# Embedding selection by one-hots: ids turned to fp32 and shifted in place, one-hots compared with constants

### What does this kernel compute?

```python
e = jnp.stack([tbl_0[ids[:, 0]], ..., tbl_25[ids[:, 25]]], axis=1)          # 2048 x 26 x 128
combined = jnp.concatenate([dense[:, None, :], e], axis=1)                  # F = 27
interactions = jnp.einsum('bfd,bgd->bfg', combined, combined)
iu, ju = jnp.triu_indices(27, k=1)
z = jnp.concatenate([dense, interactions[:, iu, ju]], axis=1)
h = jnp.concatenate([z, dense], axis=1)
h = jnp.maximum(h @ W_top1 + b_top1, 0.0)                                   # 607 -> 512
h = jnp.maximum(h @ W_top2 + b_top2, 0.0)                                   # 512 -> 256
y = h @ W_top3                                                              # 256 -> 1
```

### What was edited?

The ids of a load are turned to fp32 in place, with the first row number of the partition (8p) subtracted, one instruction for the early load and one for the late one, each followed by a wait for its end. The comparisons then read fp32 and compare with the constants 0 to 7.

```diff
+        ids_f = ids_sb[:, :, :].bitcast(F32)
...
+        ids_shifted = sem("ids_shifted")
...
             def make_onehot(i, n, first):
                 k, h = n // 2, n % 2
                 if h == 0 and k in (0, EARLY):
-                    dve.wait_ge(ids_in[k // EARLY], (i + 1) * DMA)
+                    late = k // EARLY
+                    k0, k1 = (EARLY, NS) if late else (0, EARLY)
+                    dve.wait_ge(ids_in[late], (i + 1) * DMA)
+                    dve.tensor_scalar(ids_f[:, k0:k1, :], ids_sb[:, k0:k1, :], row_ids_f[:, 0:1], None,
+                                      ALU.subtract).then_inc(ids_shifted, 1)
+                    dve.wait_ge(ids_shifted, 2 * i + late + 1)
                 if not (first and n < PARTS):
                     dve.wait_ge(onehot_used, i * (2 * NS) + n + 1 - PARTS)
                 for c in range(VH):
-                    ins = dve.tensor_scalar(onehot[:, n % PARTS, c, :], ids_sb[:, k, :],
-                                            row_ids_f[:, h * VH + c:h * VH + c + 1], None, ALU.is_equal)
+                    ins = dve.tensor_scalar(onehot[:, n % PARTS, c, :], ids_f[:, k, :],
+                                            float(h * VH + c), None, ALU.is_equal)
                 ins.then_inc(onehot_ready, 1)
```

### What did one profiled run look like?

One profiled execution on the slowest core, in us unless ns is written; L12 is line 12 of the kernel. 1 busy time (PEld: TensorE's weight loads), 2 busy tenths in 40 slices (PEclk: granted clock), 3 DMA queues, 4 the chain that ended last, 5 costly groups with the idle time before them and its releaser, 6 DMA issues.

```text
span 422.7 us, 14777 instructions
## 1 busy us (share of the span) xinstructions
PE 331.7 (78%) x6144; PEld 308.0 (73%) x6144; DVE 242.2 (57%) x702; ACT 179.9 (43%) x255; POOL 266.7 (63%) x279
## 2 busy tenths in 40 slices
PE   0342747589768997999799988996689968997776
PEld 0342647489658995899589967995489958996775
DVE  1234768559588793579357945792447835751221
ACT  2013445237433663366326642662136632663224
POOL 6727711777777777777777777777777577770000
PEclk9955888969967998999889999998869999999899
DMA  4553434747655454356534753466255243420220
GB/s 105 134 124 123 151 106 133 114 109 188 163 117 117 109 106 110 96 116 122 107 86 122 125 113 82 123 126 112 66 135 113 57 102 94 118 54 9 56 53 2
DMA packets 51801, 44.37 MB, mean 105 GB/s; under 512 B 31676, under 2 KB 45532, under 8 KB 51744
## 3 DMA queue, kind: packets, MB, share of 16 engines
q0 software_dynamic: 8704, 17.84, 23.3%
q1 hardware_dynamic: 43040, 25.64, 22.2%
HBM read 37.48 MB, written 5.98 MB: 103 GB/s over the span
## 4 chain that ended last, share of the span: by engine, by line
PE 62%; DMA 13%; issue 10%; SPq 7%; ACT 3%; POOL 2%; DVE 1%; POOLq 0%; ACTq 0%
PE select_ps L614 26%; PE gram_ps L645 14%; DMA stage<-in_tbl 7%; PE turn_ps L630 7%; PE mlp_ps L660 6%; SPq L222 4%; PE mlp_ps L674 4%; POOL rows_sb L335 2%; PE mlp_ps L662 2%; DMA rows_sb<-in_tbl,idx 2%; DMA stage<-in_w 2%; PE mlp_ps L682 2%; ACT xt L366 1%; DMA z_dram<-gram_sb 1%; SPq L232 1%
## 5 line engine op out<-in xcount | busy, mean ns | idle before, releaser
L335 POOL DMA_INDIRECT rows_sb<-in_tbl,idx x272 | 265.9, 978 | 113.1 <-issue 78.6
L614 PE MATMUL select_ps<-onehot,tab_hi 125*128 125x256 f32 x576 | 155.8, 304 | 45.8 <-DVE onehot L475 41.0
L475 DVE TENSOR_SCALAR onehot<-ids_sb,row_ids_f 125x256 fp32r<-125x256 int32 x576 | 176.2, 377 | 13.0 <-PE select_ps L614 8.4
L614 PEld LDWEIGHTS select_ps<-onehot,tab_hi 125*128 125x128 f32 x576 | 118.2, 205 | 48.8 <-issue 47.0
L614 PE MATMUL select_ps<-onehot,tab_lo 125*128 125x256 f32 x576 | 150.9, 296 | 0.0
L614 PEld LDWEIGHTS select_ps<-onehot,tab_lo 125*128 125x128 f32 x576 | 118.5, 206 | 0.0
L366 ACT COPY xt<-turn_ps 128x512 f32<-128x512 f32 (+1 forms) x80 | 92.1, 1174 | 46.4 <-PE turn_ps L630 46.4
L355 ACT COPY xt<-select_ps 128x256 f32<-128x256 f32 x72 | 49.5, 688 | 110.7 <-PE select_ps L614 109.9
L645 PE MATMUL gram_ps<-xt 128*27 128x27 f32 x4096 | 59.8, 202 | 36.6 <-issue 28.2
L645 PEld LDWEIGHTS gram_ps<-xt 128*27 128x27 f32 x4096 | 50.2, 113 | 49.2 <-issue 41.1
L486 DVE COPY gram_sb<-gram_ps 128x432 f32<-128x432 f32 x32 | 19.4, 606 | 85.7 <-PE gram_ps L645 85.5
(11 more groups left out here) (77 smaller groups left out, 247.1 us busy)
## 6 DMA issues: line engine op xcount, KB each, us to landing
ids_sb<-in_ids_cols SPq DMA_DIRECT2D x8, 750.0 KB
z_dram<-gram_sb SPq DMA_DIRECT2D x32, 182.2 KB
stage<-in_tbl SPq DMA_DIRECT2D x9, 500.0 KB
rows_sb<-in_tbl,idx POOLq DMA_INDIRECT x272, 3.6
ids_sb<-in_ids_cols SPq DMA_DIRECT2D x8, 375.0 KB
late<-z_dram SPq DMA_DIRECT2D x24, 104.0 KB
rows_sb<-in_dense SPq DMA_DIRECT2D x16, 64.0 KB
stage<-in_w SPq DMA_DIRECT2D x3, 234.0 KB
```

Source lines behind the costliest of these rows:

```text
L335: gp.indirect_dma_start(out=rows_sb[:, a, f, :], out_offset=None, in_=gathered_tables[f - 1], in_offset=bass.IndirectOffsetOnAxis(ap=idx[: ...
L475: ins = dve.tensor_scalar(onehot[:, n % PARTS, c, :], ids_sb[:, k, :], row_ids_f[:, h * VH + c:h * VH + c + 1], None, ALU.is_equal)
L614: mm = pe.matmul(select_ps[:, k % 2, 0:COLS], tab[:, k, c0:c0 + D], onehot[:, n % PARTS, c, :], start=(c0 == 0 and tab is tab_hi), stop=(c ...
```

### How long did it take before?

| what | value |
|---|---|
| time, median of three runs (lowest, highest) | 430.66 us (423.88, 431.54) |
| span of the profiled execution (its first to its last instruction; the record has no other time of it) | 422.7 us |
| mean granted TensorE clock | 0.903 |
| busy: PE, PEld, DVE, ACT, POOL | 331.7, 308.0, 242.2, 179.9, 266.7 us |
| windows of 45 us from 110 to 380 us: PE busy | 36.84, 41.67, 42.04, 41.92, 35.88, 40.71 us |
| the same windows: DVE busy | 33.21, 30.14, 29.19, 28.55, 24.74, 25.73 us |
| the chain of waits: PE; DMA; issue; SPq; DVE | 62%; 13%; 10%; 7%; 1% |
| its largest line: PE select_ps L614 | 26% |
| PE, first selection of the turn that begins in the middle of the span (chain of waits) | starts at 216.81 us |

### What did the forecast say?

TensorE was taken to bound the kernel, so VectorE's net 21 to 29 us less hardly counted; steady turns unchanged, first turn 1 us lost to 3 us gained, took the median 430.66 us to 428.5 us, range 421 to 433 us.

### Faster or slower?

New time over old: 1.0121, so slower.

The changed kernel took 432.89 us (median of 4 runs, 432.16 to 433.19). The kernel before, beside it, took 431.10 us (423.88 to 434.02). Runs that lie over 1.5% above the fastest of the same kernel are left out of the ratio, which is 1.0121 with a 95% interval of 1.0071 to 1.0171: slower by 1.2%. The medians of the four runs alone lie 1.8 us apart, 0.4%: the kernel before scatters by 10 us and the changed one by 1 us. On the third chip of the experiments, with more runs, the ratio was 1.0143 (1.0086 to 1.0201).

The account below looks back on a forecast made before the run.

Parts of the forecast that it names:

- What bounds the kernel: From 110 to 380 us TensorE was taken as the bound, busy 36 to 42 us of every 45, VectorE 25 to 33.
- the steady turns: Turns after the first: claimed unchanged, since VectorE's idle time and TensorE's some 10 us of ready work absorb the subtractions.
- The subtractions: Two a turn on VectorE, over 768 and 1,536 elements: 0.6 and 1.0 us, or 0.9 and 1.7 us at tensor_tensor's slope.
- VectorE's saving: 576 comparisons from 377 to 305 ns: 41 us in all; less the subtractions, 21 to 29 us net, hardly any on the path.
- The first turn: Eight parts' first comparisons each 0.1 to 0.3 us sooner, less 2.6 us of subtractions: between 1 us lost and 3 us gained.
- TensorE's waits for one-hots: 41.0 us in eight waits, taken to lie in the first turn, each shortened only by a few tenths of a microsecond.
- The way to the other side: VectorE's work in the first two turns, bound to GpSimd's gathers, frees them by over 2%, ending at 419 us; chance 0.12.

### Why was the prediction wrong?

The prediction was 428.5 us, some 2 us less than before, in a range of 421 to 433 us. The measured 432.89 us lies just inside the range, but the change went the other way: slower by 1.2%. That the range held is luck; the mechanism was wrong.

**What bounds the kernel.** The prediction said that TensorE bounds it and that the steady turns, those after the first, stay as they are. This step failed: it put the change's effect there at nothing and left GpSimd out. GpSimd sits on the same limit. A gather, GpSimd's instruction that fetches rows of a table, takes 0.94 us, and 0.30 us pass before the next (1.25 us from start to start), so the 34 gathers of a turn need 42.5 us, and the middle turns of before last 43 us. The page of before had this, in GpSimd's 272 gathers of 978 ns and in its row of busy tenths:

```profile
POOL 6727711777777777777777777777777577770000
```

From the eighth slice to the end of the gathers all but one stand at 7 tenths, because a gap follows each gather; such an engine is full and not idle a quarter of the time. The prediction took VectorE's and TensorE's numbers and never added up GpSimd's. In the changed kernel the gathers took 13.0 us more in all, TensorE waited 12.7 us for gathered rows instead of 3.0 us, and the profiled execution was 8.6 us longer; by the means of more runs the change cost 5.4 us. TensorE was a limit too, as the prediction said: relieved of two gathers a turn, 17.5 us in all, the kernel before gained only 1.6 us.

**The main cause.** Comparisons without a column operand (the row numbers read per partition, which the change replaced by constants) lengthen the gathers, and these pace the turns. With a constant the comparisons came at 0.22 us, and 77 of 90 gathers beside them took over 1.0 us; with a column at 0.30 us, and 8 of 133 did. With the column put back into the changed kernel, at 381 ns a comparison instead of 303 ns, the kernel took 428.1 us instead of 433.6 us, and 428.6 us was the time before, all three on one chip. That the time goes by the gathers was tried too: with two gathers a turn fewer the changed kernel and the kernel before took 423.6 and 423.5 us, on a chip where the changed kernel with all its gathers was not run. Whether the closer spacing does the harm, or the form with a constant by itself, was not tried: no run had constants at 0.30 us. That the two engines share a way into SBUF, the on-chip memory, was not measured by itself either.

The Trainium skill has this in "SBUF — State Buffer", section "SBUF: two separate sides": VectorE and GpSimd share a pair of SBUF ports, locked by one of them for a whole instruction, and during a VectorE operation that takes both of its ports GpSimd "cannot write the descriptors" of a DMA. It gives about 115 ns from the end of VectorE's operation to the release. No view here shows which ports an instruction takes. The trace agrees in part: of the 18 gathers beside a subtraction in the changed kernel, seven ended 0.12 us behind the subtraction's end. Six others ended 0.81 or 0.82 us behind it (one subtraction ran from 267.63 to 268.67 us, its gather until 269.49 us), so they seem to be held at an earlier point of their work. The last five took 0.94 or 0.95 us. What it doesn't tell is that comparisons with a column leave most gathers alone, as 125 of 133 show.

**The subtractions.** They were priced from the casts' slope at 0.6 and 1.0 us and took 0.62 and 1.06 us, and VectorE had the room, as forecast. But the 18 gathers that ran beside one took 1.36 us in the mean, against 0.94 us (1.24 us without the five that ran beside a tensor_tensor too). Put alone into the kernel before they cost 1.7 us by the means, with an interval of the ratio from 0.9995 to 1.0078, and in the changed kernel with the column put back they stand at +0.4 us: if they cost anything, it is a lesser part and not shown.

**VectorE's saving.** A comparison was put at 305 ns, after the cast of the same size, and took 303 ns. VectorE's busy time fell by 30.8 us, a little more than the 21 to 29 us forecast. The size was right and worth nothing, because VectorE wasn't the limit. Why it falls was put down to source and operand together; it is the operand alone (with int32 ids and constants a comparison took 305 ns).

**The first turn.** Forecast between 1 us lost and 3 us gained. TensorE's waits for one-hots do lie there, as the prediction took them to (all eight end before 95 us). In the two profiled executions the copy of the dense features that ends the turn began at 85.9 us instead of 89.3 us, 3.4 us sooner; but the next two turns took 91.8 us (43.5 + 48.3) instead of 85.2 us (40.9 + 44.3), and all was lost again. The gain itself isn't shown: the changed kernel with fewer gathers from the second turn on, whose first turn is the same, began that copy at 89.3 us, and the changed kernel with the column put back at 86.1 us.

**The way to the other side.** The prediction did see that VectorE's work may touch GpSimd's gathers, but with the wrong sign and in the first two turns alone: it reckoned that less busy time on VectorE frees them. Here VectorE was busy for 30.8 us less, with comparisons that stand closer, and the gathers took 13.0 us more.

### What carries over to other kernels?

Add up every engine's stream before naming the bound: for an engine that issues DMAs as GpSimd does here, take the time from one start to the next (here 1.25 us a gather) times the count of a turn, because its busy share alone hides that it is full. Where GpSimd is near the bound, a quicker VectorE instruction isn't free: look at the gathers' durations beside VectorE's rows, and where the quick form lengthens them, a slower one can be as fast or faster in the end, as the column was here. Taking work off an engine with room gave nothing here, and cost some 5 us through what it does to another.

### What did the runs show that was not expected?

- The column operand costs a comparison of 125x256 some 75 ns (381 against 303 to 305 ns), whatever the type of the source. For the subtractions with a column the slope is 0.57 ns per element ((1058 - 623) / 768), near the casts' 0.52 ns and well below the 1.04 ns of tensor_tensor; int32 sources are no slower than fp32.
- In six of the ten profiled executions a gather took 3 to 5 us. In that of before it began at 334.22 us, under sixteen comparisons with a column that ended at 337.59 us, and lasted 4.19 us, until 0.82 us behind the last of them. So comparisons with a column can hold a gather too. It had waited for its list of rows just before. With 32 gathers a turn, in the kernel before, there were three such. They may be part of the scatter of single runs (421.5 to 431.4 us for the kernel before on the second chip); that wasn't tried.
